# Twelve blocks in place of ten inside the last two attention groups of an attention and mixture-of-experts layer

### What is the reference?

```python
x = x + attention(layernorm(x), Wq, Wk, Wv)   # x: 4 x 1024 x 128, float32
h = layernorm(x)
scores = softmax(h @ w_router + b_router)     # 8 experts
e, prob = argmax(scores), max(scores)         # one expert for each row
y = relu(h @ w1[e] + b1[e]) @ w2[e] + b2[e]   # 128 -> 256 -> 128
x = x + y * prob
# attention: q, k, v = x @ W.T; softmax(q @ k.T) / sqrt(128) @ v
```

### What was edited?

Five blocks in place of four are put into group 6, and blocks 5 to 11 in place of 4 to 9 into group 7; block 12 and the rest follow. The scatters of results on GpSimd move with them. The addition of the epsilon goes from GpSimd to VectorE, and for the last group the statistics and the power run in two halves. The numbers of the experts of the last list are made before its block numbers; SyncE loads the weights of block 13 before it waits for the scattered rows, and those of blocks 21 to 24 before the last list's rows. The loads of the last blocks' weights take the expert from that list rather than working it out from the block's number. ScalarE and VectorE have their blocks moved in the same way as TensorE below.

```diff
@@ -50,8 +50,8 @@
     assert D == P and PER_BATCH == 2 and KC == 2 * T and REGION == 32
     LISTS = ((5, 0, 13), (7, 13, 8), (8, 21, BLOCKS - 21))
     FIRST, SECOND, FINAL = 0, 13, 21
-    EARLY = 10
-    BESIDE = 4
+    EARLY = 12
+    BESIDE = 5
     for groups, first, count in LISTS[:2]:
         assert first + count <= T * groups - E + 1
...
@@ -241,6 +242,10 @@
             return 2 * (k + 1) if k < 2 else T * (k + 1) - 4
+        def scaled2(r):
+            return r + 1 + (r == LAST)
         def loaded(t, ring):
             return 16 * (t // ring + 1)
@@ -253,7 +258,9 @@
         def blocks_down(t):
             if t < BESIDE or t == EARLY - 1:
                 return ps_t[:, 0:D]
-            return ps_mix[:, 0:D] if t >= EARLY and t % 2 == 0 else ps_max[:, G:G + D]
+            if t < EARLY:
+                return ps_max[:, t % 2 * G:t % 2 * G + D]
+            return ps_mix[:, 0:D] if t % 2 == 0 else ps_max[:, G:G + D]
         def slots_from(engine, numbers_of, first, count):
             return nc.values_load_multi_w_load_instructions(
...
@@ -327,23 +334,28 @@
             load_blocks(FIRST, FIRST + 4)
             load_blocks(FIRST + 4, SECOND)
             sp.wait_ge(listed, 2)
+            second = dict(zip(range(SECOND, FINAL), slots_from(mybir.EngineType.SP, slots, SECOND, FINAL - SECOND)))
+            load_weights(SECOND, expert_of(second[SECOND]))
             sp.wait_ge(rows_out[0], scattered(8))
             sp.wait_ge(rows_out[1], scattered(7))
-            load_blocks(SECOND, FINAL)
+            load_rows(SECOND, second[SECOND])
+            for t in range(SECOND + 1, FINAL):
+                load_rows(t, second[t])
+                load_weights(t, expert_of(second[t]))
             AHEAD = 4
+            sp.wait_ge(experts_listed, 1)
+            last_experts = experts_from(mybir.EngineType.SP)
+            for n in range(AHEAD):
+                load_weights(FINAL + n, last_experts[n])
             sp.wait_ge(listed, 3)
             ahead = slots_from(mybir.EngineType.SP, last_slots, 0, AHEAD)
-            for n in range(2):
-                load_weights(FINAL + n, expert_of(ahead[n]))
             sp.wait_ge(rows_out[1], scattered(9))
             for n in range(AHEAD):
                 load_rows(FINAL + n, ahead[n])
-            for n in range(2, AHEAD):
-                load_weights(FINAL + n, expert_of(ahead[n]))
             late = slots_from(mybir.EngineType.SP, last_slots, AHEAD, BLOCKS - FINAL - AHEAD)
-            for t, s in zip(range(FINAL + AHEAD, BLOCKS), late):
-                load_rows(t, s)
-                load_weights(t, expert_of(s))
+            for n in range(AHEAD, BLOCKS - FINAL):
+                load_rows(FINAL + n, late[n - AHEAD])
+                load_weights(FINAL + n, last_experts[n])
             for n in range(RING):
                 sp.wait_ge(b_out[n], 16 * len(range(n, BLOCKS, RING)))
...
@@ -371,14 +383,12 @@
                     .then_inc(scale1, 1)
             def scale_x1(r):
-                pool.wait_ge(ln2, LN_STEPS * r + LN_STEPS)
-                wait(pool, xn2_ready, T * (r - 1))
-                wait(pool, pick, PICK_STEPS * (r - 1))
-                pool.tensor_scalar(rstd2[:, r % 2, :], pay[:, r % 2, :, C_STD], EPS, None, ALU.add)\
-                    .then_inc(scale2, 1)
-                pool.wait_ge(scale2, 2 * r + 1)
-                pool.tensor_tensor(rstd2[:, r % 2, :], rstd2[:, r % 2, :], minus_half[:, :], ALU.pow)\
-                    .then_inc(scale2, 1)
+                halves = 2 if r == LAST else 1
+                for h in range(halves):
+                    js = slice(h * T // halves, (h + 1) * T // halves)
+                    pool.wait_ge(ln2, LN2_STEPS * r + (h + 1) * (2 * T // halves + 1))
+                    pool.tensor_tensor(rstd2[:, r % 2, js], rstd2[:, r % 2, js], minus_half[:, js], ALU.pow)\
+                        .then_inc(scale2, 1)
             def number_rows(r):
                 wait(pool, rows_out[r % 2], scattered(r))
...
@@ -441,22 +451,20 @@
                 if g >= 1:
                     scale_x1(g - 1)
                     number_rows(g - 1)
-                if g == LAST - 1:
-                    scatter_blocks(0, 1)
                 if g == LAST:
                     scatter_blocks(4, 6)
                 if g >= 1:
                     scatter_rows(g - 1)
                 if g == LAST - 1:
-                    scatter_blocks(1, 3)
-                if g == LAST:
-                    scatter_blocks(6, 9)
+                    scatter_blocks(0, 3)
+                if g == LAST:
+                    scatter_blocks(6, 11)
             number_rows(LAST)
-            scatter_blocks(9, 10)
+            scatter_blocks(11, 12)
             scale_x1(LAST)
-            scatter_blocks(10, 12)
+            scatter_blocks(12, 13)
             scatter_rows(LAST)
-            scatter_blocks(12, BLOCKS)
+            scatter_blocks(13, BLOCKS)
...
@@ -516,16 +524,27 @@
                     stt(rows, att[:, j, 0:D], weight[:, r % 2, j:j + 1], rows, ALU.mult, ALU.add).then_inc(x1_ready, 1)
             def stats2_of(r):
+                halves = 2 if r == LAST else 1
                 dve.wait_ge(x1_ready, T * r + T)
                 wait(dve, rows_out[r % 2], scattered(r))
-                for j in range(T):
-                    dve.bn_stats(out=stats2[:, j, :], in_=x_all[:, r * T + j, :]).then_inc(ln2, 1)
-                for j in range(T):
-                    dve.wait_ge(ln2, LN_STEPS * r + j + 1)
-                    dve.bn_aggr(out=pay[:, r % 2, j, C_MEAN:C_STD + 1], in_=stats2[:, j, :]).then_inc(ln2, 1)
+                wait(dve, xn2_ready, T * (r - 1))
+                wait(dve, pick, PICK_STEPS * (r - 1))
+                step_of = LN2_STEPS * r
+                for h in range(halves):
+                    js = range(h * T // halves, (h + 1) * T // halves)
+                    for j in js:
+                        dve.bn_stats(out=stats2[:, j, :], in_=x_all[:, r * T + j, :]).then_inc(ln2, 1)
+                    for n, j in enumerate(js):
+                        dve.wait_ge(ln2, step_of + n + 1)
+                        dve.bn_aggr(out=pay[:, r % 2, j, C_MEAN:C_STD + 1], in_=stats2[:, j, :]).then_inc(ln2, 1)
+                    dve.wait_ge(ln2, step_of + 2 * len(js))
+                    dve.tensor_scalar(rstd2[:, r % 2, js.start:js.stop], pay[:, r % 2, js.start:js.stop, C_STD], EPS,
+                                      None, ALU.add).then_inc(ln2, 1)
+                    step_of += 2 * len(js) + 1
             def shift2_of(r):
-                dve.wait_ge(scale2, 2 * r + 2)
+                dve.wait_ge(scale2, scaled2(r))
                 wait(dve, xn2_ready, T * (r - 1))
                 stt(shift2[:, r % 2, :], pay[:, r % 2, :, C_MEAN], -1.0, rstd2[:, r % 2, :], ALU.mult, ALU.mult)\
                     .then_inc(shifted2, 1)
...
@@ -609,25 +628,27 @@
                         .then_inc(listing, 1)
                     tt(past[:, 0:count, :], iota.unsqueeze(2).to_broadcast(j_by_e),
                        scan[:, 3, E:2 * E].unsqueeze(1).to_broadcast(j_by_e), ALU.is_ge).then_inc(listing, 1)
+                if 0 in parts and final:
+                    after(8)
+                    dve.reduce_sum(expert[:, 0:count], past[:, 0:count, :], axis=AX.X).then_inc(listing, 1)
                 if 1 in parts:
                     after(7)
                     tt(step[:, 0:E - 1], base[:, 1:E], base[:, 0:E - 1], ALU.subtract).then_inc(listing, 1)
-                    after(9)
+                    if final:
+                        after(9)
+                        dve.tensor_scalar(experts[:, :], expert[:, 0:count], float(E - 1), None, ALU.min)\
+                           .then_inc(experts_listed, 1)
+                    after(9 + final)
                     tt(jumps[:, 0:count, :], past[:, 0:count, :], step[:, :].unsqueeze(1).to_broadcast(j_by_e),
                        ALU.mult).then_inc(listing, 1)
-                    after(10)
+                    after(10 + final)
                     dve.reduce_sum(jump[:, 0:count], jumps[:, 0:count, :], axis=AX.X).then_inc(listing, 1)
-                    after(11)
+                    after(11 + final)
                     stt(slot[:, 0:count], iota, base[:, 0:1], jump[:, 0:count], ALU.add, ALU.add).then_inc(listing, 1)
-                    after(12)
+                    after(12 + final)
                     dve.tensor_scalar(last_slots[:, :] if final else slots[:, there], slot[:, 0:count], float(TABLE),
                                       None, ALU.min).then_inc(listed, 1)
-                    if final:
-                        dve.reduce_sum(expert[:, 0:count], past[:, 0:count, :], axis=AX.X).then_inc(listing, 1)
-                        after(13)
-                        dve.tensor_scalar(experts[:, :], expert[:, 0:count], float(E - 1), None, ALU.min)\
-                           .then_inc(experts_listed, 1)
-                    else:
+                    if not final:
```

(201 more changed lines are left out.)

2 lines of the change are left out of this document (1 added, 1 removed).

### What does the profiler show before the change?

One profiled execution on the slowest core, in us unless ns is written; L12 is line 12 of the kernel. 1 busy time (PEld: TensorE's weight loads), 2 busy tenths in 40 slices (PEclk: granted clock), 3 DMA queues, 4 the chain that ended last, 5 costly groups with the idle time before them and its releaser, 6 DMA issues. The chain is left out here.

```text
span 235.5 us, 4574 instructions
## 1 busy us (share of the span) xinstructions
PE 214.1 (91%) x1190; PEld 157.2 (67%) x1190; DVE 140.8 (60%) x516; ACT 119.2 (51%) x293; POOL 97.1 (41%) x158
## 2 busy tenths in 40 slices
PE   7999899999999999999999999999998886996920
PEld 7977456766765765775775677677777775876910
DVE  3696453774676567557449648554569793664730
ACT  2425555475565556566553455447546653563610
POOL 3804002206505603512420520753578577764570
PEclk9999999999999999999999999999999998898995
DMA  4999989999999999998100146980014895675500
GB/s 124 277 246 159 292 184 231 216 206 204 206 205 209 215 208 199 187 213 158 55 1 1 46 142 227 303 288 11 24 60 147 288 308 165 192 229 184 166 14 0
DMA packets 56265, 39.97 MB, mean 170 GB/s; under 512 B 6045, under 2 KB 51744, under 8 KB 56240
## 3 DMA queue, kind: packets, MB, share of 16 engines
q1 hardware_dynamic: 53968, 35.41, 67.9%
q0 software_dynamic: 2272, 4.27, 6.1%
HBM read 7.57 MB, written 22.09 MB: 126 GB/s over the span
## 5 line engine op out<-in xcount | busy, mean ns | idle before, releaser
L974 PE MATMUL ps_st<-qT,keysT 128*128 128x512 f32 x192 | 67.7, 466 | 0.0
L984 PE MATMUL ps_mix<-probsT,xn 128*128 128x512 f32 x128 | 64.8, 595 | 0.0
L395 POOL DMA_INDIRECT expert_rows<-pay,position x32 | 32.1, 1002 | 56.1 <-DVE nxt L570 46.4
L774 ACT ACTIVATE probsT<-ps_st 128x512 f32<-128x512 f32 x64 | 38.2, 596 | 30.7 <-PE ps_st L974 28.7
L403 POOL DMA_INDIRECT out<-block_out,block_in x39 | 38.8, 995 | 31.0 <-DVE block_out L650 20.8
L506 DVE TENSOR_REDUCE neg_max<-ps_max 128x1 bf16<-128x1024 f32 x30 | 36.7, 1225 | 16.4 <-PE ps_max L950 15.9
L974 PEld LDWEIGHTS ps_st<-qT,keysT 128*128 128x128 f32 x192 | 34.2, 189 | 17.4 <-issue 11.3
L984 PEld LDWEIGHTS ps_mix<-probsT,xn 128*128 128x128 f32 x128 | 22.4, 189 | 6.5 <-ACT probsT L774 2.2
L808 ACT ACTIVATE hiddenT<-ps_st,block_w 128x128 f32<-128x128 f32 x58 | 18.2, 365 | 8.9 <-PE ps_st L1056 8.5
L950 PE MATMUL ps_max<-keysT,qT 128*128 128x512 f32 x60 | 20.1, 416 | 0.6 <-DVE neg_max L506 0.6
L1056 PE MATMUL ps_st<-block_T,block_w 128*128 128x128 f32 x116 | 20.1, 300 | 0.0
(11 more groups left out here) (137 smaller groups left out, 325.7 us busy)
## 6 DMA issues: line engine op xcount, KB each, us to landing
expert_rows<-pad_rows SPq DMA_DIRECT2D x64, 264.0 KB, 7.9
block_w<-w_sb SPq DMA_DIRECT2D x21, 321.0 KB, 2.7
block_w<-w_sb SPq DMA_DIRECT2D x18, 193.0 KB, 2.2
block_in<-expert_rows SPq DMA_DIRECT2D x39, 66.0 KB, 2.0
w_sb<-in_L_ffn_w SPq DMA_DIRECT2D x1, 1024.0 KB, 11.1
w_sb<-in_L_ffn_w SPq DMA_DIRECT2D x2, 512.0 KB, 11.0
out<-block_out,block_in POOLq DMA_INDIRECT x39, 2.5
x_all<-in_L_attn_x SPq DMA_DIRECT2D x2, 256.0 KB, 3.1
```

The source lines that it names most:

```text
L395: pool.indirect_dma_start(out=table[:, :], out_offset=bass.IndirectOffsetOnAxis(ap=position[:, r % 2, j:j + 1], axis=0), in_=pay[:, r % 2, ...
L774: act.activation(probsT[:, c, :], ps_st[c % 2], ACT.Exp).then_inc(exp_ready, 1)
L974: last = pe.matmul(ps_st[c % 2], keysT[:, kh, at:at + P], qT[:, g % 3, qh, :], start=(i == 0), stop=(i == 2))
L984: pe.matmul(ps_mix[:, :], xn[:, (g // PER_BATCH) * KC + c, :], probsT[:, c, :], start=(c == 0), stop=(c == KC - 1)).then_inc(mixed, 1)
```

### How long did it take before?

| what | value |
|---|---|
| median of the timed runs | 234.91 us |
| the profiled execution's own time | 237.21 us |
| span of the profiled execution | 235.5 us |
| TensorE (PE) busy | 214.1 us, 91% |
| VectorE (DVE) busy | 140.8 us, 60% |
| ScalarE (ACT) busy | 119.2 us, 51% |
| GpSimd (POOL) busy | 97.1 us, 41% |
| SyncE's wait for the scattered rows before block 13 | 19.2 us |

### What was predicted before the run?

TensorE bounds group 7, GpSimd and SyncE the tail: last table scatter 193.8 plus 33.3 gives 227.1, with gaps 227.9 against 228.39, so the end comes about 1 us earlier: 234.0 us, range 231.5 to 236.8.

### What happened to the run time?

Slower: a run takes 1.2% more time than it did.

The changed kernel took 238.12 us, the median of six runs (237.14 to 238.72), beside 234.92 us before; the ratio is 1.0124 with a 95% interval of 1.0076 to 1.0172. It is slower by about 3 us.

What follows compares the result with a forecast made beforehand.

Steps and rivals of the forecast that it cites:

- The forecast of the last table scatter: End of group 7: the last table scatter moves about 4.4 us later, to 193.8 us.
- The stage had been taken to lengthen: Group 7 on TensorE: two more blocks add 2.1 us, and block 0's earlier transpose some 0.5 us.
- GpSimd's order: GpSimd before the power: six results in place of four behind group 6's table scatters, about 2 us later.
- its sum for the last result: GpSimd's tail: 193.8 plus 26 x 1.28 = 33.3 gives 227.1, with 0.5 to 1 us of gaps 227.9, against 228.39.
- The gap of 4.4 us: GpSimd's tail before: last result at 228.39 against 224.0 at its pace, put down to loads SyncE gave late.
- One result fewer to scatter behind the last table scatter: GpSimd's tail: 26 results follow in place of 27, each at a pace of 1.28 us.
- SyncE would no longer wait for block 12's result: SyncE's loads in the tail: that 5.03 us landing no longer waited for, helping to offset SyncE's later start.
- The rival named ahead of the result: Attention stage stalls, SyncE starts 6 us later without being quicker: about 237 us; slower by over 0.5% had chance 0.27.

### Why was the prediction wrong?

**The main cause.** The kernel is slower because its two more blocks hold up the last attention group, and with it the scatter of that group's rows into the table. In the traces that scatter moved from 189.4 to 194.3 us. Eighteen of the 39 blocks can be loaded only after it has landed, and GpSimd scatters their results every 1.28 us with the two blocks and without. With everything of the change but the two blocks the kernel took 232.83 us; with them 238.12. By the ratios the blocks cost 4.8 us and the rest gains 1.9 us.

The end does not follow that scatter alone. After the change the first rows of the last list were issued 3.0 us behind its start, as soon as it had landed. Without the two blocks they were issued 4.3 us behind it, at 193.84, because SyncE was still loading weights that the change puts ahead of them. So the scatter moved by 4.8 us between these two profiles, and the rows and the last result by 3.5 and 3.6 us.

**Where the 4.8 us come from.** With bare TensorE products in place of the two blocks, 2.1 us of them, about what the blocks' own products had been put at, the kernel took 234.70 us: 1.8 us is TensorE's time in groups that it already filled. With the power of the last group's variances put ahead of the results of blocks 9 to 11 on GpSimd the changed kernel took 236.43 us: 1.7 us is the power standing behind results. That leaves 1.3 us, give or take 1.1 us by the intervals. Two things in the traces have that size, and no run parts them. One is TensorE's waits in group 6, 1.35 us, for block 0's rows and for a bank that VectorE had yet to read. The other is results that still stood ahead of the table scatters when the power had been put first: the first one then began 2.3 us after the positions of its rows were ready, and 0.9 us after them in the changed kernel. This last share stays open.

**The clock.** TensorE stood idle from 185.6 to 188.3 us after the change, and from 188 to 192 us its granted clock was 0.50, the lower of its two levels. In this trace that did not delay the table scatter: TensorE's products for the routing ran in that stretch, but from VectorE's choice of the experts to its use of the products 0.69 us passed, and 0.89 before. Nor did GpSimd wait for a block's result from the last table scatter on. No run shows what the clock costs at the median.

**The forecast of the last table scatter came near, in part by luck.** It was put at 193.8 us and began at 194.33. The stage had been taken to lengthen by 2.1 to 2.6 us; its end moved by 3.1 us (TensorE's product with the values of group 7, 175.53 to 178.67), and counted from group 5 against the kernel without the two blocks by 3.9. GpSimd's order had been taken as about 2 us; the power waited 2.05 us behind the variances where it had waited 0.59, so that the order added 1.5. The variances themselves came 0.6 us later behind the stage, with two blocks and without, and 0.3 us came back behind the power.

**The step that failed: the figure for before.** The prediction set its sum for the last result, 227.9 us, against 228.39 us, the last result of the profiled execution before, and took the difference, rounded up from 0.5 to about 1 us, off the median. That execution took 237.21 us where the median was 234.91. A second profile of the kernel before, of an execution of 234.34 us, has the last result at 225.53. Against that figure the same sum gives 2.4 us slower, within a microsecond of what was measured. The sum itself looks better than it was: the last result after began at 227.98, but in an execution 1.0 us below the median.

**The gap of 4.4 us was taken for waits that the change ends.** Before, GpSimd's tail of 27 results ran 4.4 us behind its pace of 1.28 us, and the prediction put all of it down to loads that SyncE gave late. That was so only in that execution. In the second profile the tail fell 2.0 us behind its pace (188.99 + 27 x 1.28 = 223.55, against 225.53). The change could win back that much and not twice as much, and it did: the rest of the change alone gains 1.9 us. Its loads are issued every 1.28 us in place of 1.44, and the last row load went out at 214.52 in place of 217.96 us.

**One result fewer to scatter behind the last table scatter, 26 in place of 27.** The medians give nothing for it. With the result scatters of four blocks left out, 5.1 us of GpSimd's work, the changed kernel took 237.94 us in place of 238.12 and the kernel before 235.43 in place of 234.75. GpSimd looked continuously busy from the last table scatter to the end, yet it had slack: with the four gone it waited 2.13 and 3.81 us for results of VectorE, the longer time for the first block of the last list. Single profiles leave a doubt: without the two blocks the tail of 27 results took 34.84 us, with them the tail of 26 took 33.65, one scatter's pace less.

**SyncE would no longer wait for block 12's result, which took 5.03 us to land.** It held: after the change that result isn't on the chain. But it was worth less than it looked. It held up one load, the rows of block 24, until 195.88 us, and in the second profile of the kernel before these were issued at 193.74. The tail after took 33.7 us against 36.5 in that second profile, and the scatter's delay outweighs the 2.9 us between them.

**The rival named ahead of the result**, a denser block chain that stalls the attention stage and starts SyncE 6 us later, no quicker than before, came nearest with its 237 us. It gave the cause in part: the stalls are there, but SyncE's loads of the last list started 4.9 us later (192.50 to 197.36), and SyncE was quicker and not the same.

### What carries over to other kernels?

Before a difference between two states is applied to a median, compare the profiled execution's own time with that median: an execution 2.3 us above it carries time that the change won't find again, here 2.9 us at the last result. When work is moved ahead of an event that releases the rest, price what it does to that event first; the work taken from behind the event is worth something only if it stood behind the release, and not in the wait for it. An engine that runs in order and looks always busy may only be filling the wait: leaving out some of its work shows it. When the shares of a loss are taken from differences of runs, their intervals add up too: a remainder of 1.3 us with 1.1 us of doubt does not name its cause, however well one row of a trace fits it.

### What did the runs show of the hardware?

The same kernel's tail, from the last table scatter to the last result, took 38.96 us in one execution and 36.54 in another. SyncE spends 1.44 us to issue a block's two loads when the expert is worked out from the block's number in registers, and 1.28 us when it is already in one; over fourteen blocks that is 2.2 us, an estimate from the two figures. A power of two columns twice took GpSimd 1.41 us, and one of four columns 1.13 us, so halving it cost 0.3 us of GpSimd's time. Indirect scatters issued back to back started every 1.28 us, each busy for 0.97. The same kind of scatter, of 128 rows, took 2.87 us to land in one execution and 4.22 in another, from its start. The Trainium skill, "DMA: Bandwidth & Descriptors", section "Latency and other measured facts", gives about 1 us to the first byte of such a DMA and puts it down to GpSimd's emission; the rows of 0.97 us agree with that, and the 0.30 us between two rows comes on top.
